# A decoder layer with routed experts: tile 0 loaded and transposed earlier, group 7's scores ahead of group 6's output, and the merged changes at the start, in the routing stretch and at the end

## The chip, the cores and the metric

The kernel runs on one core of one Trainium2 chip. The metric is the device time of the program in microseconds (us), taken several times. One execution was also profiled; its span, from the first to the last instruction, is a little shorter than its device time. Engines are called TensorE (PE in the profile, with PEld for its weight loads), VectorE (DVE), ScalarE (ACT), GpSimd (POOL) and SyncE (SP), which here only issues transfers.

## What is computed

The input x is 32 sequences of 128 rows of 128 values. Three residual steps follow each other. All arithmetic is float32; products are split by the kernel into a high and a low part where it needs that.

```python
x = x + bank(layernorm(x))       # scores = h @ k.T (1024 keys), scaled by their norm over the keys, gelu, @ v
x = x + cross(layernorm(x), ctx) # softmax attention over 77 context rows per sequence, with Wq, Wk, Wv and biases
x = x + experts(layernorm(x))    # rms norm, 8 gate logits, softmax, best 2 of 8 experts, weights normed to 1;
                                 # each expert: (silu(h @ w1.T) * (h @ w3.T)) @ w2.T with 448 hidden columns
```

## The kernel before

The 32 sequences are 8 groups of 4 tiles (GT = 4, W = 512 rows a group). The first part runs over the groups as a software pipeline written out by hand: in iteration i TensorE computes the scores of group i with the 1024 keys, eight chunks of 128 (`bank_rows`, `bank_values`), and between the chunks one step each of the cross attention of group i-1 (`attn_rows`, `attn_keys`, `attn_bias`, `attn_scores`, `attn_vals`) and of group i-2 (`attn_probs`, `attn_out`, `router_rows`, `router_logits`). Every engine has its own list of the same steps, and every list is executed in its order. Ahead of it, in iteration -1, stand the Gram matrix of the keys (`bank_gram`: key products, two copies by ScalarE, two more products), the centring of the transposed keys, idle products (`stay_busy`) and the projection, norm and transposition of group 0.

The second part is the experts. Rows are routed in three rounds (groups 0 to 2, 3 and 4, 5 to 7). VectorE picks two experts for each row and computes each row's place (`choose`, `next_rows`, `rows_of`), TensorE counts (`route`), GpSimd scatters the normed rows to memory by indirect transfers (`send`), in which rows of one expert lie together, and `stage_parts` and `stage_table` make the list of tiles: 71 tiles of 128 rows, each of one expert. SP loads tile n into one of 11 buffers (`load`); these lie over the buffers of xT, which the first part still uses. TensorE transposes the rows (`rows_T`), multiplies by the two halves of the first weights (`up`), transposes the gated result of the tile before and multiplies that of three tiles before by the second weights (`turn_and_down`). A sum of two halves of the output bank is made by VectorE (`sum_y`) into one of 3 buffers, and GpSimd scatters it to memory. Until `sum_y` of a tile has run, TensorE can't start the next output (`y_copied`). The lists `places` say beside which tile each step of the routing of round 2, and of the remaining attention of the last two groups, stands: 2n ahead of the second `up` of tile n on TensorE and ahead of `gated_rows` on VectorE, 2n + 1 after it.

In between stands the hand-over, written out by hand: TensorE runs the remaining attention steps of groups 6 (`prev`) and 7 (`last`) and the first tile. VectorE and ScalarE have lists of their own for it.

At the end the outputs are read back group by group (`results`) once their tiles are stored, and added to the residual: groups 0 to 5 by GpSimd (`combine`, two adds a group, one beside each tile from tile step COMBINE on, ahead of the later outputs in its queue), groups 6 and 7 by VectorE after the last tile.

## Time and profile before

| | us |
|---|---|
| median of 3 runs (lowest, highest) | 404.85 (403.16, 406.72) |
| profiled execution, device time | 402.21 |
| its span | 400.5 |
| TensorE busy in the span | 359.5 |
| VectorE, ScalarE, GpSimd busy | 270.9, 229.6, 207.8 |

Times in the profile are from the start of the span. A line gives an instruction's start and length, its engine, its line in the kernel, what it writes and reads, and in brackets how long its engine was idle before it and what ended that. The products of TensorE are pipelined, so their lengths overlap; the distance of two starts is what a product costs in a row of them.

### The profile page before, as it was taken

Reading aid. Unit: us, or ns where it says so; the run is one execution under the profiler, and the core shown is the slowest. Engines: PE = TensorE matmul, PEld = TensorE weight load, DVE = VectorE, ACT = ScalarE, POOL = GpSimd, SP = SyncE. Lnnn points to the kernel's source line nnn. Section 1 sums busy time; section 2 is a strip of 40 time slices with the busy share of each in tenths; the row PEclk is TensorE's granted clock in tenths of the full one; section 3 lists DMA queues with packets and bytes.
Section 4 is the critical chain, followed back from the end, with each engine's and each line's share of the span. In section 5 each row is a group of like instructions: output and inputs, shape, how many; then the busy total and the mean of one; then the engine's idle time right before and its main releaser. Section 6 shows DMA issues by size and latency. Waiting matters only on the chain.

```text
span 400.5 us, 8120 instructions
## 1 busy us (share of the span) xinstructions
PE 359.5 (90%) x2154; PEld 292.0 (73%) x2154; DVE 270.9 (68%) x881; ACT 229.6 (57%) x570; POOL 207.8 (52%) x222
## 2 busy tenths in 40 slices
PE   4899999999998999978857799999999999999930
PEld 3666657676766776757746598999999999999820
DVE  1233233835369827776779888888888888888832
ACT  1253686877777676555836555555555555555510
POOL 2141454642423586466782577777433333349980
PEclk9999999999999999998989899999999999999985
DMA  7742323321210111103211124242311112256724
GB/s 204 213 138 73 104 85 114 116 72 44 74 42 2 37 44 47 34 27 82 67 49 40 55 73 122 82 119 79 85 54 54 55 54 56 54 148 178 223 84 159
DMA packets 31866, 34.46 MB, mean 86 GB/s; under 512 B 5088, under 2 KB 24672, under 8 KB 31824
## 3 DMA queue, kind: packets, MB, share of 16 engines
q1 hardware_dynamic: 27504, 25.02, 22.4%
q0 software_dynamic: 4320, 8.92, 6.6%
q8 instruction: 21, 0.34, 0.4%
q14 instruction: 21, 0.17, 0.1%
HBM read 21.92 MB, written 12.01 MB: 85 GB/s over the span
## 4 chain that ended last, share of the span: by engine, by line
PE 66%; DVE 9%; POOL 8%; DMA 6%; ACT 5%; issue 4%; SPq 1%; POOLq 0%; DVEq 0%; ACTq 0%
PE s L410 25%; PE o_acc L427 12%; PE gb L635 6%; POOL yrows L1382 3%; PE tb L632 3%; PE gb L638 2%; PE vb L632 2%; POOL xa L1373 2%; DMA hk<-yrows 2%; DMA hk<-kT 2%; PE ab L632 2%; POOL xa L1376 2%; PE o_acc L608 2%; PE qb L481 1%; PE gb L436 1%
## 5 line engine op out<-in xcount | busy, mean ns | idle before, releaser
L1382 POOL DMA_INDIRECT yrows<-ysb,xT_s x71 | 68.4, 963 | 65.4 <-DVE ysb L1192 56.4
L635 PE MATMUL gb<-w,turned_hi 128*128 x284 | 90.3, 365 | 1.4 <-DVE ysb L1192 1.4
L1320 POOL DMA_INDIRECT hrows<-hk,pos x64 | 62.4, 975 | 19.4 <-issue 18.2
L427 PE MATMUL o_acc<-shared,vN_s 128*128 128x512 f32 x128 | 65.7, 605 | 0.0
L694 ACT ACTIVATE shared<-s 128x512 f32<-128x512 f32 x64 | 37.5, 596 | 48.8 <-PE s L410 48.7
L410 PE MATMUL s<-w_hi,hT_hi 128*128 x142 | 59.4, 418 | 2.2 <-ACT silu L827 1.1
L635 PEld LDWEIGHTS gb<-w,turned_hi 128*128 128x128 f32 x284 | 56.6, 199 | 6.0 <-issue 1.8
L410 PE MATMUL s<-w_lo,hT_hi 128*128 x142 | 52.7, 371 | 0.0
L410 PE MATMUL s<-w_hi,hT_lo 128*128 x142 | 52.6, 371 | 0.0
L410 PE MATMUL s<-turned_hi,kT_hi 128*128 128x512 f32 x64 | 48.0, 750 | 0.3 <-DVE turned_lo L893 0.3
L1173 DVE SCALAR_TENSOR_TENSOR shared<-silu,xT_s,s 128x448 f32<-128x448 f32 x71 | 47.7, 672 | 0.3
L638 PE MATMUL gb<-w,turned_lo 128*128 x213 | 47.9, 225 | 0.0
L638 PEld LDWEIGHTS gb<-w,turned_lo 128*128 128x128 f32 x213 | 41.1, 193 | 0.0
L827 ACT ACTIVATE silu<-s 128x448 f32<-128x448 f32 x71 | 38.0, 536 | 0.1
L822 ACT ACTIVATE hT_hi<-o_acc,rms_s 128x128 fp32r<-128x128 f32 x71 | 26.0, 367 | 20.3 <-PE o_acc L608 20.2
L1192 DVE TENSOR_REDUCE ysb<-gb 128x128 f32<-128x256 f32 x71 | 30.1, 425 | 9.6 <-PE gb L635 3.2
L410 PEld LDWEIGHTS s<-w_hi,hT_hi 128*128 128x128 f32 x142 | 27.5, 194 | 7.9 <-issue 3.8
L632 PE MATMUL tb<-ident,shared 128*128 128x128 f32 x104 | 29.1, 284 | 3.3 <-DVE ysb L1192 3.3
L1273 POOL TENSOR_TENSOR rn<-nsq,neghalf 128x4 f32<-128x4 f32 x8 | 8.2, 1020 | 45.5 <-DVE nsq L887 45.5
L632 PE MATMUL vb<-ident,shared 128*128 128x128 f32 x104 | 28.8, 282 | 2.5 <-DVE ysb L1192 2.5
L1178 DVE SCALAR_TENSOR_TENSOR hT_lo<-o_acc,rms_s,hT_hi 128x128 fp32r<-128x128 f32 x71 | 24.9, 351 | 7.1 <-ACT hT_hi L822 4.9
L410 PEld LDWEIGHTS s<-w_hi,hT_lo 128*128 128x128 f32 x142 | 27.2, 192 | 2.1
(206 smaller groups left out, 803.6 us busy)
## 6 DMA issues: line engine op xcount, KB each, us to landing
xT_s<-hrows SPq DMA_DIRECT2D x71, 65.0 KB, 1.9
hk<-yrows SPq DMA_DIRECT2D x8, 512.0 KB, 4.5
w_raw<-w13T SPq DMA_DIRECT2D x8, 448.0 KB, 3.5
xT_s<-xT SPq DMA_DIRECT2D x8, 256.0 KB, 4.0
w_raw<-w2T SPq DMA_DIRECT2D x8, 256.0 KB, 3.8
out<-xa SPq DMA_DIRECT2D x8, 256.0 KB
cT<-ctxT SPq DMA_DIRECT2D x8, 154.0 KB, 3.2
yrows<-ysb,xT_s POOLq DMA_INDIRECT x71
```

Of the source, the lines that this page charges most:

```text
L410: mm = nc.tensor.matmul(dst, left[a], right[b], start=(k == 0), stop=(k == 2))
L427: nc.tensor.matmul(obank[:], vN_s[:, c, :], gated[:, c % 2, :], start=(c == 0), stop=(c == NC - 1)).then_inc(s["av_done"], 1)
L632: t = nc.tensor.transpose(act_bank(m)[0:width, c * P:(c + 1) * P], act_s[:, m % FU, c * P:c * P + width], ident[:])
L635: mm = nc.tensor.matmul(gbank[:, 0:2 * P], turned_hi[:, u, c * P:(c + 1) * P], w2_2[:, bass.ds(at_c, 2 * P)], start=(c == 0), stop=(c == IW))
L638: nc.tensor.matmul(gbank[:, 0:P], turned_lo[:, u, c * P:(c + 1) * P], w2_2[:, bass.ds(at_c, P)], start=False, stop=False)
L694: nc.scalar.activation(gated[:, c % 2, :], sbank[c % 2][:], ACT.Gelu).then_inc(s["gelu_done"], 1)
L822: nc.scalar.activation(hT_hi[:, n % FU, :], obank[:, 0:P], ACT.Copy, scale=rms_s[:]).then_inc(s["hT_hi_ready"], 1)
L827: nc.scalar.activation(silu[:], sbank[0][:, 0:I], ACT.Silu).then_inc(s["silu_done"], 1)
L1173: V.scalar_tensor_tensor(out=act_s[:, n % FU, :], in0=silu[:], scalar=hrow[:, n % RING, D + 1:D + 2], in1=sbank[1][:, 0:I], op0=ALU.mult, ...
L1192: V.tensor_reduce(ysb[:, n % FU, :], gbank[:, 0:2 * P].rearrange("p (k d) -> p d k", k=2), AX.X, ALU.add).then_inc(s["y_copied"], 1)
L1320: G.indirect_dma_start(hrows, bass.IndirectOffsetOnAxis(pos[k][:, t:t + 1], 0), kept[:, t // GT % HB, t % GT, k, :], None).then_inc(sent[t ...
L1382: G.indirect_dma_start(yrows, bass.IndirectOffsetOnAxis(hrow[:, m % RING, D:D + 1].bitcast(U32), 0), ysb[:, m % FU, :], None).then_inc(y_f ...
```

## The change

At the start SP issues group 0's transfers ahead of the transposed keys. TensorE runs the Gram chain first and centres the keys after the projection of group 0, into two banks, each half released by itself; ScalarE and VectorE take the first half ahead of, the second after the copies of group 0's transposed rows. Six idle products stand in the place of eleven.

In the hand-over SP waits for seven groups' first sums only, which frees the buffer of group 6 under tiles 0 to 2, and for the eighth ahead of tile 3. TensorE transposes tile 0 at the head of the remaining attention steps; group 7's scores stand ahead of group 6's output, and group 6's router rows after tile 0's products. ScalarE and VectorE take tile 0's copies earlier in their lists.

In the first 10 tiles both halves of the output are accumulated in one bank range, with three products of 128 columns in the place of one of 256 and one of 128, and ScalarE copies the result. Output buffers are 6. The counting of round 2 and the routing steps behind it stand later in the lists. The list of round 2's tiles has three parts (up to group 5, group 6, group 7) in the place of two.

At the end GpSimd adds groups 0 to 4 and starts one tile step earlier, VectorE adds groups 5 to 7; group 6 is read when its tiles are stored, group 7 in two halves.

```diff
+POOL_GROUPS = 5
+SUMMED = 10
...
+YB = 6
...
-        COMBINE = EARLY + LAG + 3
+        COMBINE = EARLY + LAG + 2
...
@@ -290,9 +305,9 @@
             for h in range(2):
                 chunks = slice(h * NC // 2, (h + 1) * NC // 2)
                 sp.dma_start(kN_s[:, chunks, :], k_rows[:, chunks, :]).then_inc(s["k_in"] if h == 0 else s["k_rest_in"], 16)
-            sp.dma_start(kT_s, kT).then_inc(s["kT_in"], 16)
             load_xT(0)
             load_x(0, 1, s["x0_in"])
+            sp.dma_start(kT_s, kT).then_inc(s["kT_in"], 16)
             load_x(1, 2, s["x1_in"])
             sp.dma_start(vN_s[:], vN.rearrange("(c p) d -> p c d", p=P)).then_inc(s["v_in"], 16)
             load_xT(1)
...
-            sp.wait_ge(s["x1T_ready"], NG)
+                for u in range(YB):
+                    sp.wait_ge(y_free[u], 16 * len(range(u, end, YB)))
+
+
+            sp.wait_ge(s["x1T_ready"], NG - 1)
             sp.wait_ge(s["stage_ready"], 1)
             for g in ROUNDS[0]:
                 sp.wait_ge(sent[g], SENT)
             for n in range(TILES):
+                if n == FREED_FIRST:
+                    sp.wait_ge(s["x1T_ready"], NG)
...
-                if EARLY + RING <= n < EARLY + RING + HB:
+                if EARLY + RING <= n < EARLY + RING + 3:
                     results(n - EARLY - RING)
-            for g in range(HB, DONE_EARLY):
-                sp.wait_ge(combined[g - HB], 1)
+            for g in range(3, DONE_EARLY):
+                sp.wait_ge(combined[g - 3], 1)
                 results(g)
-            for g in range(DONE_EARLY - HB):
-                store(g)
-            for g in range(DONE_EARLY - HB, DONE_EARLY):
+                store(g - 3)
+            tiles_stored(NEXT)
+            sp.wait_ge(combined[DONE_EARLY - 3], 1)
+            results(DONE_EARLY)
+            for g in range(DONE_EARLY - 3, POOL_GROUPS):
                 store(g)
             tiles_stored(TILES)
-            for g in range(DONE_EARLY, NG):
-                results(g)
-            for g in range(DONE_EARLY, NG):
+            for h in range(2):
+                sp.dma_start(last_got(h), yrows[0:YT, :].rearrange("(p t k) d -> p t k d", t=NT, k=2)[:, last_rows(h), :, :]).then_inc(
+                    y_in[last] if h == 0 else y_half_in, 16)
+            for g in range(POOL_GROUPS, DONE_EARLY + 1):
                 store(g)
-            sp.wait_ge(s["stored"], 16 * NG)
+            for h in range(2):
+                sp.wait_ge(combined[last], h + 1)
+                sp.dma_start(out[last_rows(h)].rearrange("b t d -> t b d"), xa[:, last_rows(h), :]).then_inc(s["stored"], 16)
+            sp.wait_ge(s["stored"], 16 * (NG + 1))
...
+                if i == 0 and c in (0, NC // 2):
+                    pe.wait_ge(s["kT_ready"], 1 + c // (NC // 2))
...
-            IDLE = {1: 11, 5: 5}
+            IDLE = {1: 6, 5: 5}
...
                 mm.then_inc(s["gram_done"], 1)
-                pe.wait_ge(s["kT_in"], 16)
                 pe.wait_ge(s["setup_ready"], 1)
-                for c in range(2):
-                    mm = nc.tensor.matmul(sbank[c][:], centre[:], kT_s[:, c * W:(c + 1) * W], start=True, stop=True)
-                mm.then_inc(s["kc_centred"], 1)
                 pe.wait_ge(s["gram_a_ready"], 1)
                 nc.tensor.matmul(gbank[:, P:2 * P], gram_a[:], centre[:], start=True, stop=True).then_inc(s["gram_c"], 1)
                 pe.wait_ge(s["gram_b_ready"], 1)
                 nc.tensor.matmul(gbank[:, 2 * P:3 * P], centre[:], gram_b[:], start=True, stop=True).then_inc(s["gram_cc"], 1)
+
+            def bank_keys():
+
+                pe.wait_ge(s["kT_in"], 16)
+                for c in range(2):
+                    nc.tensor.matmul(keys_bank[c][:], centre[:], kT_s[:, c * W:(c + 1) * W], start=True, stop=True).then_inc(s["kc_centred"], 1)
...
+                    if i == FIRST and c == 1:
+                        bank_keys()
...
+                    if there(d) and d < SUMMED:
+                        nc.tensor.matmul(gbank[:, 0:P], turned_hi[:, u, c * P:(c + 1) * P], w2_2[:, bass.ds(at_c, P)],
+                                         start=(c == 0), stop=False)
+                        mm = nc.tensor.matmul(gbank[:, 0:P], turned_hi[:, u, c * P:(c + 1) * P], w2_2[:, bass.ds(at_c + P, P)],
+                                              start=False, stop=(c == IW))
+                        if c < IW:
+                            nc.tensor.matmul(gbank[:, 0:P], turned_lo[:, u, c * P:(c + 1) * P], w2_2[:, bass.ds(at_c, P)],
+                                             start=False, stop=False)
+                    elif there(d):
...
-                      9: [(route, 2)]}
+                      12: [(route, 2)]}
...
-            for step, g in ((attn_probs, prev), (attn_keys, last), (attn_rows, last), (attn_bias, last), (attn_out, prev)):
-                step(g)
             fetch(0)
+            pe.wait_ge(s["x1T_ready"], NG)
             rows_T(0)
-            for step, g in ((attn_scores, last), (router_rows, prev)):
+            for step, g in ((attn_probs, prev), (attn_keys, last), (attn_rows, last), (attn_bias, last), (attn_scores, last), (attn_out, prev)):
                 step(g)
             pe.wait_ge(s["kb_ready"], NG)
             pe.wait_ge(s["w_split"], 2 * E)
-            pe.wait_ge(s["w2_zeroed"], 1)
             pe.wait_ge(s["hT_ready"], 1)
             up(0, number(number_reg[0]), 0, sbank[0], 0, s["a_done"])
             up(0, number(number_reg[0]), 1, sbank[1], 0, s["g_done"])
+            router_rows(prev)
             attn_vals(last)
...
+            def keys_hi(c):
+                act.wait_ge(s["kc_centred"], c + 1)
+                nc.scalar.copy(kT_hi[:, c * W:(c + 1) * W], keys_bank[c][:]).then_inc(s["kT_hi_ready"], 1)
...
-                    act.wait_ge(s["kc_centred"], 1)
-                    for c in range(2):
-                        nc.scalar.copy(kT_hi[:, c * W:(c + 1) * W], sbank[c][:]).then_inc(s["kT_hi_ready"], 1)
+                    keys_hi(0)
                     normed(0)
                     copy_hnT(0)
+                    keys_hi(1)
                     return
...
+            rows_hi(0)
             for step, g in ((copy_pT, prev), (keys, last), (key_bias, last)):
                 step(g)
-            rows_hi(0)
...
+            def copy_y(n):
+                act.wait_ge(s["y_done"], n + 1)
+                wait(act, y_free[n % YB], 16 * (n // YB))
+                nc.scalar.copy(ysb[:, n % YB, :], gbank[:, 0:P]).then_inc(s["y_copied"], 1)
+
             def tile(n):
+                if 0 <= n - LAG - 1 < SUMMED:
+                    copy_y(n - LAG - 1)
...
-                    link(V.tensor_tensor(early[:], carry[:], run[:, :, DONE_EARLY * GT - a - 1], ALU.add))
-                link(V.tensor_tensor(carry[:], carry[:], run[:, :, n - 1], ALU.add))
+                    for k, g in enumerate((DONE_EARLY, DONE_EARLY + 1, NG)):
+                        link(V.tensor_tensor(ends[:, k * E:(k + 1) * E], carry[:], run[:, :, g * GT - a - 1], ALU.add))
+                else:
+                    link(V.tensor_tensor(carry[:], carry[:], run[:, :, n - 1], ALU.add))
 
             def rows_of(r):
...
+                    whole_tiles(ends[:, :], P - 1)
+                    V.tensor_tensor(avail[:, E:3 * E], full[:, E:3 * E], full[:, 0:2 * E], ALU.subtract)
                 else:
-                    V.tensor_copy(pad_at[:], carry[:])
-                    V.tensor_tensor(avail[:, 0:E], limit[:], taken[:, 0:E], ALU.subtract)
-                    link(V.tensor_tensor(avail[:, E:2 * E], full[:], limit[:], ALU.subtract))
-                link(V.tensor_tensor_scan(starts[:, 1:parts + 1], ones2E[:, 0:parts], avail[:, 0:parts], 0.0, ALU.mult, ALU.add))
+                    whole_tiles(carry[:, :], 0)
+                link(V.tensor_tensor(avail[:, 0:E], full[:, 0:E], taken[:, 0:E], ALU.subtract))
+                link(V.tensor_tensor_scan(starts[:, 1:parts + 1], ones3E[:, 0:parts], avail[:, 0:parts], 0.0, ALU.mult, ALU.add))
                 link(V.tensor_tensor(base[:, 0:E], taken[:, 0:E], starts[:, 0:E], ALU.subtract))
                 if q == 2:
-                    link(V.tensor_tensor(base[:, E:2 * E], limit[:], starts[:, E:2 * E], ALU.subtract))
...
                     def keys_lo(c):
                         dve.wait_ge(s["kT_hi_ready"], c + 1)
-                        V.tensor_tensor(kT_lo[:, c * W:(c + 1) * W], sbank[c][:], kT_hi[:, c * W:(c + 1) * W].bitcast(F32),
+                        V.tensor_tensor(kT_lo[:, c * W:(c + 1) * W], keys_bank[c][:], kT_hi[:, c * W:(c + 1) * W].bitcast(F32),
                                         ALU.subtract).then_inc(s["kT_ready"], 1)
...
+                    copy_hnT(0)
                     keys_lo(1)
-                    copy_hnT(0)
...
             def sum_y(n):
                 dve.wait_ge(s["y_done"], n + 1)
-                wait(dve, y_free[n % FU], 16 * (n // FU))
-                V.tensor_reduce(ysb[:, n % FU, :], gbank[:, 0:2 * P].rearrange("p (k d) -> p d k", k=2), AX.X, ALU.add).then_inc(s["y_copied"], 1)
-
-            for step, g in ((add_bank, last), (norm2, last), (add_attn, prev)):
+                wait(dve, y_free[n % YB], 16 * (n // YB))
+                V.tensor_reduce(ysb[:, n % YB, :], gbank[:, 0:2 * P].rearrange("p (k d) -> p d k", k=2), AX.X, ALU.add).then_inc(s["y_copied"], 1)
+
+            for step, g in ((add_bank, last), (norm2, last)):
                 step(g)
             rows_lo(0)
+            add_attn(prev)
...
-                      11: [(copy_counts, 2), (next_rows, 2)],
-                      13: [(rows_of, 2)],
-                      14: [(mix_weights, 2)],
-                      16: [(stage_taken, 1)],
-                      17: [(stage_parts, 2)],
-                      19: [(stage_table, 2)]}
+                      12: [(stage_taken, 1)],
+                      13: [(copy_counts, 2), (next_rows, 2)],
+                      15: [(rows_of, 2)],
+                      16: [(mix_weights, 2)],
+                      18: [(stage_parts, 2)],
+                      20: [(stage_table, 2)]}
 
             def tile(n):
-                if there(n - LAG - 1):
+                if there(n - LAG - 1) and n - LAG - 1 >= SUMMED:
...
-            for g in range(DONE_EARLY, NG):
+            for g in range(POOL_GROUPS, DONE_EARLY + 1):
                 dve.wait_ge(y_in[g], 16)
                 tl = slice(g * GT, (g + 1) * GT)
                 link(V.tensor_tensor(xa[:, tl, :], xa[:, tl, :], got(g)[:, :, 0, :], ALU.add))
                 V.tensor_tensor(xa[:, tl, :], xa[:, tl, :], got(g)[:, :, 1, :], ALU.add).then_inc(combined[g], 1)
+            for h in range(2):
+                dve.wait_ge(y_in[last] if h == 0 else y_half_in, 16)
+                tl = last_rows(h)
+                link(V.tensor_tensor(xa[:, tl, :], xa[:, tl, :], last_got(h)[:, :, 0, :], ALU.add))
+                V.tensor_tensor(xa[:, tl, :], xa[:, tl, :], last_got(h)[:, :, 1, :], ALU.add).then_inc(combined[last], 1)
...
                     pool.wait_ge(s["y_copied"], m + 1)
                     G.indirect_dma_start(yrows, bass.IndirectOffsetOnAxis(hrow[:, m % RING, D:D + 1].bitcast(U32), 0),
...
-                if 0 <= n - COMBINE < 2 * DONE_EARLY:
+                if 0 <= n - COMBINE < 2 * POOL_GROUPS:
```

## Rows read from the trace of the kernel before

**Rows 1.** windows: busy us (instructions) of PE, PEld, DVE, ACT, POOL; PEclk, DMA, GB/s.

```profile
176.60:190.80 14.20, 10.06 (x61) 8.58 (x61) 8.53 (x40) 8.07 (x26) 9.20 (x10) 0.88 0.29 74
200.80:234.00 33.20, 24.57 (x144) 20.89 (x145) 27.74 (x101) 16.16 (x44) 18.40 (x20) 0.90 0.17 47
386.50:400.50 14.00, 0.00 (x0) 0.00 (x0) 2.68 (x4) 0.00 (x0) 2.82 (x3) 0.55 0.45 145
```

**Rows 2.** timeline of the start, TensorE and ScalarE.

```profile
7.77 0.27 ACT L796 COPY stream<-gb 128x128 f32<-128x128 f32 x1 [5.69 <-PE gb L541]
9.12 3.62 PE L546 MATMUL s<-hk,centre 128*128 128x512 f32 x4 [1.38 <-DMA hk<-kT]
12.99 0.27 ACT L798 COPY stream<-gb 128x128 f32<-128x128 f32 x1 [4.95 <-PE gb L549]
14.15 1.16 PE L436 MATMUL gb<-gram,xT_s 128*128 128x128 f32 x8 [0.35 <-ACT gram L800]
18.41 0.66 PE L404 MATMUL tb<-ident,hn 128*128 128x128 f32 x4 [0.64 <-ACT hn L699]
20.47 0.51 PE L410 MATMUL s<-turned_hi,kT_hi 128*128 128x512 f32 x1 [0.28 <-DVE turned_lo L893]
```

**Rows 3.** timeline, issue of group 0's rows; DMA view, KB and us to landing.

```profile
2.86 0.98 SPq L279 DMA_DIRECT2D xa<-x  x2
...
xa<-x SPq DMA_DIRECT2D x2, 256.0 KB, 8.0
```

**Rows 4.** chain that ended last, from 172 to 192: start, length, what.

```profile
178.86 2.38 DMA hrows<-hk,pos
182.01 1.76 DMA xT_s<-hrows
183.81 0.33 PE o_acc L608
190.80 0.87 PE s L410 x3
```

**Rows 5.** timeline of the hand-over, TensorE and VectorE.

```profile
178.86 0.63 PE L404 MATMUL vb<-ident,probs 128*77 128x128 f32 x4 [2.22 <-DVE probs L928]
180.85 1.35 PE L466 MATMUL gb<-cT,u_s 128*128 128x308 f32 x2
183.98 1.02 PE L481 MATMUL qb<-mkeys,stream 128*128 128x77 f32 x8
185.04 0.91 DVE L916 SCALAR_TENSOR_TENSOR negsc<-qb,rstd,raw 128x77 f32<-128x77 f32 x4
```

**Rows 6.** windows, one of three slow stretches (others from 207.0 and 227.45).

```profile
179.65:183.05 3.40, 3.40 (x13) 2.63 (x12) 1.44 (x9) 1.40 (x3) 0.52 (x2) 0.51 0.07 21
```

**Rows 7.** waits of TensorE, 200.8 to 234: total us, count, longest.

```profile
PE tb L632 <- DVE ysb L1192: 3.3, 2, 2.2
PE qb L530 <- DVE chosen L1009: 2.6, 1, 2.6
```

**Rows 8.** waits of VectorE, 200.8 to 234.

```profile
DVE hT_lo L1178 <- ACT hT_hi L822: 3.0, 2, 2.0
```

**Rows 9.** windows of line L1192 alone, the sums of an output.

```profile
200.80:234.00 33.20, 3.38 (x8) 0.90 0.17 47
```

**Rows 10.** timeline, TensorE's output step: starts of its turns.

```profile
198.72 0.27 PE L632 MATMUL tb<-ident,shared 128*128 128x128 f32 x1
199.01 0.29 PE L632 MATMUL tb<-ident,shared 128*128 128x128 f32 x1
```

**Rows 11.** timeline of the end, GpSimd and VectorE.

```profile
358.92 1.29 POOL L1373 TENSOR_TENSOR xa<-xa,hk 128x512 f32<-128x512 f32 x1 [1.23 <-DMA hk<-yrows]
...
386.12 1.27 POOL L1376 TENSOR_TENSOR xa<-xa,hk 128x512 f32<-128x512 f32 x1
388.84 0.96 POOL L1382 DMA_INDIRECT yrows<-ysb,xT_s  x1 [0.30 <-issue]
...
394.95 0.69 DVE L1237 TENSOR_TENSOR xa<-xa,hk 128x512 f32<-128x512 f32 x1 [8.48 <-DMA hk<-yrows]
```

More of the change, by code:

```diff
@@ L166, in decoder_kernel @@
         at_i, carry, taken = sb("at_i", [P, E + 1], I32), sb("carry", [P, E]), sb("taken", [P, E + 1])
-        count_i, full_i = sb("count_i", [P, E], I32), sb("full_i", [P, E], I32)
-        early = sb("early", [P, E])
-        full, limit = sb("full", [P, E]), sb("limit", [P, E])
-        avail, starts = sb("avail", [P, 2 * E]), sb("starts", [P, 2 * E + 1])
-        base, step_to, room = sb("base", [P, 2 * E + 1]), sb("step_to", [P, 2 * E]), sb("room", [P, E])
-        past, steps_past = sb("past", [P, 2 * E]), sb("steps_past", [P, 2 * E])
-        owner, wrap, moved = sb("owner", [P, 1]), sb("wrap", [P, 1]), sb("moved", [P, 1])
+        count_i, full_i = sb("count_i", [P, 3 * E], I32), sb("full_i", [P, 3 * E], I32)
+        ends = sb("ends", [P, 3 * E])
+        full = sb("full", [P, 3 * E])
+        avail, starts = sb("avail", [P, 3 * E]), sb("starts", [P, 3 * E + 1])
+        base, step_to, room = sb("base", [P, 3 * E + 1]), sb("step_to", [P, 3 * E]), sb("room", [P, E])
+        past, steps_past = sb("past", [P, 3 * E]), sb("steps_past", [P, 3 * E])
+        owner, wrap, moved = sb("owner", [P, 1]), [sb(f"wrap{k}", [P, 1]) for k in range(2)], sb("moved", [P, 1])
         expert, tile_at = sb("expert", [P, len(COUNTS)], I32), sb("tile_at", [P, len(COUNTS)], I32)
@@ L208, in decoder_kernel @@
         hrow_in = [sem(f"hrow_in{u}") for u in range(RING)]
-        y_free = [sem(f"y_free{u}") for u in range(FU)]
+        y_free = [sem(f"y_free{u}") for u in range(YB)]
         sent = [sem(f"sent{g}") for g in range(NG)]
         y_in = [sem(f"y_in{g}") for g in range(NG)]
+        y_half_in = sem("y_half_in")
         combined = [sem(f"combined{g}") for g in range(NG)]
@@ L230, in decoder_kernel @@
         last, prev = NG - 1, NG - 2
-        assert LAG == FU
+        FREED_FIRST = W // R
+        assert LAG == FU and prev % XB == 0 and last % XB == 1
         ACT_ROWS = prev
@@ L269, in got, with last_rows, last_got @@
             return hk[:, at:at + GT * 2 * D].rearrange("p (t k d) -> p t k d", t=GT, k=2)
+        def last_rows(h):
+            return slice(last * GT + h * GT // 2, last * GT + (h + 1) * GT // 2)
+        def last_got(h):
+            return got(last)[:, h * GT // 2:(h + 1) * GT // 2, :, :]
         kept = hk[:, :].rearrange("p (g t k r) -> p g t k r", g=HB, t=GT, k=2)
@@ L354, in tiles_stored @@
             def tiles_stored(end):
-                for u in range(FU):
-                    sp.wait_ge(y_free[u], 16 * len(range(u, end, FU)))
-            sp.wait_ge(s["x1T_ready"], NG)
+                for u in range(YB):
+                    sp.wait_ge(y_free[u], 16 * len(range(u, end, YB)))
+            sp.wait_ge(s["x1T_ready"], NG - 1)
             sp.wait_ge(s["stage_ready"], 1)
@@ L1057, in mix_weights, with whole_tiles @@
                 t.then_inc(s["weights_ready"], 1)
-            def whole_tiles(dst, ends, plus):
-                link(V.tensor_scalar(count_i[:], ends[:], float(plus), None, ALU.add))
-                link(V.tensor_scalar(full_i[:], count_i[:], int(math.log2(P)), None, ALU.arith_shift_right))
-                link(V.tensor_copy(dst[:], full_i[:]))
+            def whole_tiles(upto, plus):
+                n = upto.shape[1]
+                link(V.tensor_scalar(count_i[:, 0:n], upto, float(plus), None, ALU.add))
+                link(V.tensor_scalar(full_i[:, 0:n], count_i[:, 0:n], int(math.log2(P)), None, ALU.arith_shift_right))
+                link(V.tensor_copy(full[:, 0:n], full_i[:, 0:n]))
@@ L1065, in stage_parts @@
             def stage_parts(q):
[L1067 to L1068 removed]
+                parts = 3 * E if q == 2 else E
                 if q == 2:
[L1070 to L1076 removed]
@@ L1396, in _ @@
                     send(rows[2], 1 + (n % 8 == 0))
-                if 0 <= n - COMBINE < 2 * DONE_EARLY:
+                if 0 <= n - COMBINE < 2 * POOL_GROUPS:
                     combine(*divmod(n - COMBINE, 2))
-            for n in range(TILES + LAG + 1, COMBINE + 2 * DONE_EARLY):
+            for n in range(TILES + LAG + 1, COMBINE + 2 * POOL_GROUPS):
                 combine(*divmod(n - COMBINE, 2))
```

33 lines of the change are left out of this document (17 added, 16 removed).

## The prediction

> **What bounds the kernel now.** I read the busy table by stage first, to see which engine holds which stretch [rows 1]. Three stretches have room. In the hand-over from attention to experts (176.6 to 190.8) no engine is full and TensorE is busy 10.06 of 14.20 us. In the first expert tiles, beside the routing of round 2 (200.8 to 234.0), VectorE is busiest, 27.74 of 33.20 us, and TensorE's clock averages 0.90. In the last 14 us TensorE does nothing. Between 234 and 386 TensorE is busy throughout, one tile in 2.47 us (GpSimd's adds, one beside each tile, are 27.20 apart over eleven tiles [rows 11]), and the change adds nothing there that lasts.
>
> The chain of waits says what sets the hand-over [rows 4]. It runs through GpSimd's last scatter of round 0 at 178.86, its landing 2.38 us later, SP's load of tile 0 at 182.01, the landing, and TensorE's transposition of tile 0 at 183.81. So the scatter releases the load, not the end of group 7's attention. From there the chain goes by group 7's scores (183.98), its shifted scores on VectorE (185.04) and the exponentials to tile 1's first products at 190.80 [rows 4, 5].
>
> The start is another chain [rows 2]: TensorE waits for the transposed keys, centres both halves for 3.62 us, and only then goes on with the Gram chain, which opens the projection of group 0 at 14.15. The first scores stand at 20.47.
>
> **The change part by part, start.** The Gram chain no longer stands behind the keys. Its first copy ends at 8.04 [rows 2]; one small product (0.6: the second copy came 0.25 after the end of the passes over the keys at 12.74, and 0.35 went from a copy to the next product) brings the second copy to about 8.6, and from second copy to projection is 1.16, so the projection starts at 9.8 instead of 14.15. Before 12.5 TensorE runs slowly: four passes of 512 columns over the keys take 3.62 [rows 2], or 0.22 to 0.23 for 128 columns, where the projection's eight passes of 128 columns take 0.145 each. I read that as the lower and the higher of the clock's two levels, 1.2 and 2.4 GHz. At the lower one the projection lasts 1.75 and the keys could start at 11.6. They must also have landed: their transfer, issued fifth now, takes the place of group 0's rows, which were issued at 2.86 and needed 8.0 us, so about 10.9 [rows 3]. It is just in time. Two slow and two fast passes end at 14.2, six idle products instead of eleven take 1.4, and the transposition of group 0 begins at 15.6 where it was 18.41; from there to the first scores is 2.06 as before [rows 2]. Gain 2.8. Bounds: 1.4 if keys land at 12.3, 4.1 if TensorE is fast from 11. The halved key copies lie beside this on ScalarE and VectorE. Nothing downstream takes the gain back: the attention stage runs on TensorE and no wait on a transfer ends late in it.
>
> **Hand-over.** Loading tile 0 already when group 6's buffer is free removes nothing, since the scatter releases the load after that [rows 4]; the sends are untouched. What the reordering adds is a wait at the head of TensorE's queue. Queued behind the transposition, until 183.81, are now the transposed probabilities of group 6 (they ran at 178.86), group 7's keys, rows and bias (180.85) and group 6's output. From the first of these to the end of the bias took about 2.6 at half clock [rows 5, 6], and the bias waits inside for ScalarE's copy of the keys, itself now behind tile 0's copy and the probabilities' copy. So group 7's scores start at about 184.1 + 3.0 = 187.1 instead of 183.98, and group 6's output follows 0.9 later. Its sum comes to VectorE before group 7's shift, and VectorE also waits first for group 7's row statistics: the shift starts at about 189.8 instead of 185.04 [rows 5]. From shift to tile 1's first products the steps are the same (5.76 in the old trace), with the keeping of group 6's rows now late too, 0.3 more: 195.8 against 190.80. Loss 5.0. With TensorE at full speed behind the wait I get 4.2; with one more slow stretch, 6.7. I take 5.0, because a shorter idle time, 2.2 us, already brought a slow stretch of 3.4 us here [rows 6], and this one lasts from 176.6 to 183.8.
>
> **Routing stretch.** For eight tiles VectorE is a single chain: 33.2 us are 27.74 of work, 3.0 of waiting for a copy behind TensorE, and small gaps [rows 1, 8]. The 3.0 are TensorE's: the counting product waited 2.6 for the choice and blocked the tile behind it [rows 7]. It now stands three places later, when the choice is long made, so they go. Eight sums of an output, 3.38 [rows 9], leave VectorE; ScalarE copies instead, an estimated 0.3 each from its copies of 128x128 (0.27), and ScalarE is busy only 16.16 of 33.2. That also frees TensorE: its 3.3 us of waiting for two of these sums was for the routing steps ahead of them [rows 7]. The three-part table adds three small operations and saves three conversions: nothing. Gain on VectorE 3.0 + 3.4 = 6.4. TensorE pays: each of the first ten tiles has four weight loads and products more. Transposition, wide and narrow product take 0.29 to 0.31 together [rows 10], so about 0.10 for each, 0.41 a tile; it lies in TensorE's idle time except in the last two or three, 1.0. And when VectorE is 6.4 early, TensorE, still one tile's output behind, is the bound for the last 0.4 of it. Net gain 5.0; between 3.0 (a slow stretch stays) and 6.4.
>
> The Trainium skill, "TensorE: Matmul & The Clock Gate", section "Back-to-back issue gap", gives 56 ns for an isolated product of 128 columns and about 81 ns for a stream with weight loads. By it a tile would pay 0.22 to 0.33 instead of 0.41, and the sum would be 0.2 to 0.5 better; the rows of this trace say 0.10 each, which I keep.
>
> The later routing moves round 2's sends back by one tile on GpSimd, ahead of queued output rows. Six output buffers instead of three take that up; I cost it at nothing, and up to 1 if the cover fails.
>
> **End.** GpSimd's twelve adds follow each other every 2.47 us, and the last output row leaves at 388.84, after TensorE ended [rows 11]. Two adds leave, but the first still starts when group 0's results have landed, now with one more output row behind it. Counting: ten slots, the last add at 381.2, one output row at 382.6 and four more at 1.29 each, so the last leaves at 387.8; 388.7 if group 3's results, issued after the last tile loads now, hold an add up. I take 388.2. After it came landing and read-back to the first add at 394.95 (6.1 us), four adds of 0.69 one after another to 397.7, and store and end at 400.5 [rows 11]. Group 6 is read early and its adds run before; the last group comes in halves. Read-back 5.3 to 6.0, adds of the second half 0.7 after it, a half store an estimated 2.5, 0.7 for stores of groups 5 and 6 that now run beside: end at about 398.2. Gain 2.3; bounds 0.9 and 3.4.
>
> The Trainium skill, "DMA: Bandwidth & Descriptors", section "Rules for kernel authors", speaks against halves: two transfers share the same 16 engines, so one full transfer serves as well. By it the second half lands when the whole would have, and the gain would be about 1.5.
>
> **Sum.** -2.8 + 5.0 - 5.0 - 2.3 = -5.1. The profiled execution took 402.21 with a span of 400.5, so 397.1 on its scale. It lies 2.6 below the median of the runs, 404.85; on the median's scale I predict 399.8.
>
> **Rivals.** Each is given on the median's scale.
> (a) The transposition first costs nothing, because tile 0 lands as soon as group 6's buffer is free. The order of SP's code would allow it; the scatter at 178.86 speaks against. Time 404.85 - 2.8 - 5.0 - 2.3 = 394.8.
> (b) The routing stretch keeps its length, because ScalarE's copies stand ahead of its other work and so hold the same tiles: -2.8 + 5.0 - 1.0 - 2.3, 403.8. For it: TensorE still waits for that copy. Against: ScalarE is idle half the time [rows 1].
> (c) Slower: the clock. After 7 us of waiting TensorE starts the chain slowly, waits 2 us again for group 7's exponentials, and falls again. Each such stretch is 3.4 us at half speed, up to 1.7 us lost [rows 6]. With two more at the hand-over the loss is 8.4, and with two in the routing stretch the gain there is 1.6: -2.8 + 8.4 - 1.6 - 2.3 = +1.7, 406.5. It decides from the third extra stretch on. Against: with the sums gone the gaps that I find in the routing stretch are about 1 us.
>
> **How the numbers follow.** My forecast 0.58, (a) 0.14, (b) 0.20, (c) 0.08. The forecast's own bounds are 397 to 402.5. The range for eight in ten takes in (a) at its upper side and (b): 395.5 to 404.0. One per cent, 4.05 us, is about what a measurement of this kernel tells from no change, so the limits are 400.8 and 408.9. Of the forecast about four fifths lie below 400.8, of (a) all: faster 0.60. (b), the rest and most of (c): same 0.36. Slower 0.04.
>
> **What the changed profile would show.** Start: first scores at about 17.7, the Gram copy's release at about 9.8. Hand-over: the scatter still releases tile 0's load, TensorE idle until its transposition, group 7's scores about 3 us after it, and some 12 us from transposition to tile 1's first products (7.0 before). Routing: no wait of TensorE for the choice, at most one slow stretch, and about 5 us less from there to the steady tiles. End: last output row to last instruction about 10 us (11.7 before). I am wrong if the load of tile 0 is issued earlier relative to the last scatter, if TensorE fills the wait, or if ScalarE's new copies end the waits of TensorE.

## The result and the profile after

The changed kernel takes 401.09 us (median of 20 runs, 399.89 to 403.15), the kernel before 403.8 (20 runs, 400.6 to 408.74); the ratio is 0.9954, 95% interval 0.9932 to 0.9977, so 0.9 to 2.7 us faster. Ratios, here and below, leave out slow runs, over 1.5% above their kernel's fastest (here six of the kernel before), which the medians include. The forecast was 5.05 faster; measured are 1.9 by the ratio and 2.7 between the medians. The time lies in the stated range and the sign is right, but the gain is far smaller than forecast. The profiled execution took 401.71 with a span of 400.0, only 0.5 below the one before: that one (402.21) was quick for its kernel. What follows compares the two profiled executions, term by term; since they differ by 1.4 to 2.2 us less than the runs do, the terms together are off by about as much.

The columns of this table are distances between starts in the timeline: from the span's start to the last four value products of group 7; from there to tile 4's transposition (the hand-over); to tile 16's (the routing); to tile 68's; and to the end.

| | to last values | hand-over | routing | tiles 16 to 68 | end | span |
|---|---|---|---|---|---|---|
| before | 174.68 | 23.31 | 44.55 | 128.33 | 29.63 | 400.5 |
| changed | 171.67 | 31.86 | 39.72 | 128.54 | 28.21 | 400.0 |
| difference | -3.01 | +8.55 | -4.83 | +0.21 | -1.42 | -0.5 |
| forecast | -2.8 | +5.0 | -5.0 | 0 | -2.3 | -5.1 |

Start, timeline of TensorE in the changed kernel, for [rows 2]:

```profile
9.95 1.16 PE L461 MATMUL gb<-gram,xT_s 128*128 128x128 f32 x8 [0.35 <-ACT gram L841]
10.95 1.02 PE L578 MATMUL s<-hk,centre 128*128 128x512 f32 x2
14.20 0.66 PE L427 MATMUL tb<-ident,hn 128*128 128x128 f32 x4
16.26 0.50 PE L433 MATMUL s<-turned_hi,kT_hi 128*128 128x512 f32 x1 [0.28 <-DVE turned_lo L940]
```

The projection starts at 9.95 (forecast 9.8), and the first scores are 4.21 early, because TensorE was quick from 9.95 on here: two of the four passes over the keys take 0.85 (10.95 to 11.80), where all four took 3.62 before. The chain that ended last shows what took 1.2 of it back: ScalarE stands in its order at the split of the first expert's weights, whose transfer landed at 22.10, and group 1's norm comes behind that.

```profile
16.61 5.49 DMA w_raw<-w2T
...
23.98 1.27 ACT hn L736 x4
```

Hand-over, the same view, for [rows 4] (start, length, what):

```profile
175.83 2.28 DMA hrows<-hk,pos
178.87 1.80 DMA xT_s<-hrows
```

The scatter still releases the load. Timeline of TensorE, for [rows 5], and the shift on VectorE:

```profile
180.81 0.45 PE L637 MATMUL o_acc<-ident,xT_s 128*128 128x128 f32 x1 [7.18 <-DMA xT_s<-hrows]
181.04 1.06 PE L427 MATMUL vb<-ident,probs 128*77 128x128 f32 x4
183.78 1.35 PE L491 MATMUL gb<-cT,u_s 128*128 128x308 f32 x2
184.93 1.49 PE L506 MATMUL qb<-mkeys,stream 128*128 128x77 f32 x8
188.06 0.91 DVE L963 SCALAR_TENSOR_TENSOR negsc<-qb,rstd,raw 128x77 f32<-128x77 f32 x4
191.98 0.63 PE L427 MATMUL vb<-ident,probs 128*77 128x128 f32 x4 [1.99 <-DVE probs L975]
193.83 0.74 PE L433 MATMUL s<-w_hi,hT_hi 128*128 x1
...
203.53 0.27 PE L637 MATMUL o_acc<-ident,xT_s 128*128 128x128 f32 x1
```

Read the brackets: 7.18 us idle ahead of the transposition, then 1.99 for group 7's exponentials. The windows (busy time of PE, PEld, DVE, ACT, POOL, then granted clock, DMA share and GB/s) show what followed each. The first two rows are the hand-over and the routing, the last two parts of the hand-over:

```profile
171.67:203.53 31.86, 22.31 (x111) 18.75 (x111) 15.00 (x62) 16.67 (x45) 17.49 (x20) 0.73 0.19 55
203.53:243.25 39.72, 36.23 (x262) 32.62 (x261) 34.30 (x120) 24.53 (x73) 24.69 (x27) 1.00 0.19 57
181.00:185.00 4.00, 4.00 (x14) 3.03 (x14) 0.94 (x5) 1.47 (x3) 0.00 (x0) 0.50 0.31 72
192.40:199.40 7.00, 7.00 (x31) 6.42 (x30) 3.54 (x16) 4.11 (x11) 5.58 (x7) 0.53 0.12 40
```

The same two stretches of the kernel before:

```profile
174.68:197.99 23.31, 18.76 (x111) 15.28 (x111) 15.22 (x62) 16.64 (x45) 15.87 (x18) 0.93 0.27 71
197.99:242.54 44.55, 35.14 (x222) 30.52 (x221) 38.02 (x130) 22.72 (x63) 27.13 (x30) 0.92 0.19 55
```

In the hand-over the same 111 products take 3.55 us more of TensorE, and it is idle for 5.0 more. In the routing VectorE has 3.72 less work, TensorE 1.09 more, and the clock is full.

End, GpSimd and VectorE, for [rows 11]:

```profile
359.60 1.30 POOL L1429 TENSOR_TENSOR xa<-xa,hk 128x512 f32<-128x512 f32 x1 [3.79 <-DMA hk<-yrows]
...
369.88 1.28 POOL L1429 TENSOR_TENSOR xa<-xa,hk 128x512 f32<-128x512 f32 x1 [0.40 <-DMA hk<-yrows]
...
375.51 1.28 POOL L1429 TENSOR_TENSOR xa<-xa,hk 128x512 f32<-128x512 f32 x1 [0.73 <-DMA hk<-yrows]
...
389.56 1.02 POOL L1438 DMA_INDIRECT yrows<-ysb,xT_s  x1 [0.30 <-issue]
...
394.73 0.43 DVE L1293 TENSOR_TENSOR xa<-xa,hk 128x256 f32<-128x256 f32 x1 [4.98 <-DMA hk<-yrows]
```

GpSimd waits for results at three adds, so its last row leaves at 389.56, no earlier than before. From there to the end it is 10.4 us (forecast 10, before 11.7).

### The profile page after: what moved, and what is told of

The parts are those of the page before. It is cut to its first block, busy times and chain, and to the rows that moved or that the text cites. A ratio compares the mean times of both kernels' runs of the same rounds, so it can differ in the third digit from the quotient of the medians.

```text
span 400.0 us, 8229 instructions
## 1 busy us (share of the span) xinstructions
PE 361.6 (90%) x2184; PEld 296.2 (74%) x2184; DVE 268.7 (67%) x875; ACT 231.7 (58%) x580; POOL 205.4 (51%) x220
## 4 chain that ended last, share of the span: by engine, by line
PE 71%; DVE 11%; ACT 4%; SPq 4%; DMA 4%; issue 3%; POOL 2%; POOLq 0%; DVEq 0%; ACTq 0%
PE s L433 27%; PE o_acc L452 11%; PE gb L673 7%; PE gb L676 3%; PE tb L661 3%; PE vb L661 3%; PE ab L661 2%; PE vb L518 2%; PE o_acc L637 2%; PE qb L506 2%; DMA w_raw<-w2T 1%; PE vb L496 1%; PE qb L533 1%; DVE shared L1223 1%; PE gb L491 1%
## 5 line engine op out<-in xcount | busy, mean ns | idle before, releaser
L673 PE MATMUL gb<-w,turned_hi 128*128 x244 | 77.0, 363 | 1.4 <-DVE ysb L1242 1.4
L1376 POOL DMA_INDIRECT hrows<-hk,pos x64 | 62.4, 975 | 24.6 <-issue 18.2
L673 PEld LDWEIGHTS gb<-w,turned_hi 128*128 128x128 f32 x244 | 48.7, 200 | 5.5 <-issue 1.8
L676 PE MATMUL gb<-w,turned_lo 128*128 x183 | 40.8, 223 | 0.0
L676 PEld LDWEIGHTS gb<-w,turned_lo 128*128 128x128 f32 x183 | 35.2, 192 | 0.0
L1242 DVE TENSOR_REDUCE ysb<-gb 128x128 f32<-128x256 f32 x61 | 25.9, 424 | 8.1 <-PE gb L673 3.1
L1329 POOL TENSOR_TENSOR scales<-t,neghalf 128x8 f32<-128x8 f32 x8 | 13.2, 1656 | 28.3 <-DVE t L991 28.3
```

The costliest lines, as they stand in the source:

```text
L673: mm = nc.tensor.matmul(gbank[:, 0:2 * P], turned_hi[:, u, c * P:(c + 1) * P], w2_2[:, bass.ds(at_c, 2 * P)], start=(c == 0), stop=(c == IW))
L676: nc.tensor.matmul(gbank[:, 0:P], turned_lo[:, u, c * P:(c + 1) * P], w2_2[:, bass.ds(at_c, P)], start=False, stop=False)
L1242: V.tensor_reduce(ysb[:, n % YB, :], gbank[:, 0:2 * P].rearrange("p (k d) -> p d k", k=2), AX.X, ALU.add).then_inc(s["y_copied"], 1)
L1376: G.indirect_dma_start(hrows, bass.IndirectOffsetOnAxis(pos[k][:, t:t + 1], 0), kept[:, t // GT % HB, t % GT, k, :], None).then_inc(sent[t ...
```

## The experiments

Ratios are to the kernel before, timed on the same chip in the same session, with 95% intervals (its medians are 404.76, 402.55 and 402.65 in the three sessions). The sessions were on different chips, and the changed kernel was timed apart from them (403.8), so between sessions a difference of ratios tells more than one of medians. A point is 1% of the time, some 4 us.

**The order taken back.** `order_undone` has the old order in all four lists:

```diff
-            fetch(0)
-            pe.wait_ge(s["x1T_ready"], NG)
-            rows_T(0)
-            for step, g in ((attn_probs, prev), (attn_keys, last), (attn_rows, last), (attn_bias, last), (attn_scores, last), (attn_out, prev)):
+            for step, g in ((attn_probs, prev), (attn_keys, last), (attn_rows, last), (attn_bias, last), (attn_out, prev)):
                 step(g)
+            fetch(0)
+            rows_T(0)
+            for step, g in ((attn_scores, last), (router_rows, prev)):
...
-            rows_hi(0)
             for step, g in ((copy_pT, prev), (keys, last), (key_bias, last)):
                 step(g)
+            rows_hi(0)
...
```

> The merged kernel with the hand-over's order as before on TensorE, ScalarE, VectorE and SyncE. Theory W (the wait at the head of TensorE's queue and the half clock behind it cost 8.5 us from the last scatter to tile 4): about 8 us below the changed kernel, 393, tile 1's first products about 3 us ahead of those of the kernel before. Rival R (the routing behind has its own due time, so that what the hand-over gives is lost again by tile 16): 397 to 400, with tile 16 less than 3 us ahead of the changed kernel's.

395.51 us, 0.9776 (0.9722 to 0.983). Theory W in the main: the order costs 5.6 us between the medians and 1.8 points, some 7 us, between the ratios; in the profiles the hand-over is 27.04 instead of 31.86 and the routing is as long as in the changed kernel, so R falls.

```profile
171.87:198.91 27.04, 21.77 (x111) 18.16 (x111) 15.29 (x62) 16.80 (x45) 18.41 (x20) 0.81 0.26 69
198.91:238.67 39.76, 36.21 (x261) 32.54 (x260) 34.32 (x120) 24.57 (x73) 23.76 (x26) 1.00 0.19 54
```

But 8 was too much: 3.7 of the 8.55 stay with the old order in this execution, and tile 1's first products came 1.6 ahead of those of the kernel before (189.25), not 3. Its timeline and two windows say where:

```profile
176.05 0.63 PE L425 MATMUL vb<-ident,probs 128*77 128x128 f32 x4 [2.22 <-DVE probs L973]
...
180.95 0.33 PE L635 MATMUL o_acc<-ident,xT_s 128*128 128x128 f32 x1 [1.46 <-DMA xT_s<-hrows]
```

```profile
181.00:185.00 4.00, 4.00 (x21) 3.66 (x22) 3.07 (x16) 2.32 (x10) 2.47 (x3) 0.66 0.52 122
185.00:193.00 8.00, 6.58 (x35) 5.99 (x34) 3.44 (x17) 5.56 (x13) 6.44 (x7) 0.71 0.35 83
```

After the same 2.22 idle TensorE here ran fast to the transposition, stood 1.46 for the load, and ran at half clock for much of the time behind it (mean 0.66 from 181 to 185, 0.71 from 185 to 193). In the kernel before, the half clock came at once [rows 6]; the products that it slowed had to wait for the same load in any case [rows 5].

`first_undone` puts back tile 0's transposition and ScalarE's copy alone; the scores stay ahead of the output:

```diff
+            for step, g in ((attn_probs, prev), (attn_keys, last), (attn_rows, last), (attn_bias, last)):
+                step(g)
             fetch(0)
-            pe.wait_ge(s["x1T_ready"], NG)
             rows_T(0)
+            for step, g in ((attn_scores, last), (attn_out, prev)):
...
```

> The changed kernel, with tile 0's transposition and its copy behind group 7's bias again; group 7's scores stay ahead of group 6's output. Theory W: the transposition's place is nearly the whole price, so 393, within 1 us of the kernel with the whole order undone. Rival O (the scores ahead of the output, which makes group 6's residual late on VectorE, is a good part of it): 396 or more.

397.24 us, 0.9824 (0.9767 to 0.9881); the hand-over is 26.58 in the profile. Not to be told from the whole order undone, and 1.3 of its 1.8 points: the transposition's place is most of the price. The median lies in rival O's range; whether the scores' place costs something too, the intervals leave open.

**The waits filled.** `kept_busy` puts idle products, which compute nothing that is used, into the two waits:

```diff
             pe.wait_ge(s["x1T_ready"], NG)
+            stay_busy(36)
             rows_T(0)
...
-            places = {0: [(attn_probs, last)],
+            places = {0: [(lambda g: stay_busy_on(18), 0), (attn_probs, last)],
```

> The changed kernel, with 36 idle products ahead of tile 0's transposition and 18 ahead of the transposed probabilities of group 7, which fill TensorE's two waits and nothing else. Theory C (of the 8.5 us some 4 are the half clock behind the waits, not the waits): granted clock 1.0 in both stretches, 4 us below the changed kernel, 397. Rival N (the chain behind the waits is set by copies and VectorE, the clock hardly counts): 400.5 to 401.5.

404.04 us, 0.9972 (0.9939 to 1.0004). Neither: the 36 products are 72 passes in the trace, and the filling ran past the wait.

```profile
176.83 9.93 PE L591 MATMUL o_acc<-ident 128*128 128x128 f32 x72 [2.73 <-DVE stream L953]
186.60 0.27 PE L637 MATMUL o_acc<-ident,xT_s 128*128 128x128 f32 x1
```

The transposition is 5.8 later than in the changed kernel, but the hand-over only 1.9 longer (33.79). `kept_busy_short` has 12 and 8:

> As the kernel with both waits filled, with 12 and 8 idle products in the place of 36 and 18 (each is two passes in the trace, and the longer ones ran past the waits). Theory C (half clock behind the waits is some 4 to 5 us of the price): tile 0's transposition at 181 as in the changed kernel, tile 1's first products some 10 us later instead of 13.0, tile 4's rows 17.5 us later instead of 22.7; in all 396 to 397.5. Theory N (the clock hardly counts): 400.5 to 402.

397.2 us, 0.9885 (0.9853 to 0.9916). Theory C. The transposition comes at 181.18, tile 4's 18.2 later, the granted clock is 1.00, and the hand-over lasts 27.15 with tile 0 still transposed first:

```profile
172.19:199.34 27.15, 21.86 (x152) 18.64 (x152) 14.91 (x62) 16.49 (x45) 15.61 (x18) 1.00 0.23 60
```

```profile
181.18 0.33 PE L637 MATMUL o_acc<-ident,xT_s 128*128 128x128 f32 x1 [1.36 <-DMA xT_s<-hrows]
...
192.13 0.47 PE L433 MATMUL s<-w_hi,hT_hi 128*128 x1 [0.42 <-DVE hT_lo L1234]
```

So 4.7 of the 8.55 hang on half clock in these two executions: 2.1 from the transposition to tile 1's products (10.95 instead of 13.02, where C had some 10) and 2.5 from there to tile 4 (7.21 instead of 9.70; 7.19 in the kernel before). In the runs it is less, 0.7 points or 2.8 us.

**The premise made true.** `sends_early` lets four scatters of round 0 go ahead of group 5's third scales:

```diff
-            SENDS = {5: (0, 0, 0, 5), 6: (1, 4, 5, 0), 7: (1, 3, 5, 0)}
+            SENDS = {5: (0, 0, 0, 5), 6: (1, 4, 5, 0), 7: (1, 7, 1, 0)}
```

> The changed kernel, with four of the last five scatters of round 0 ahead of group 5's third scales on GpSimd (7 and 1 in the place of 3 and 5), in a stretch of 5.2 us where it waits. Theory W: the load of tile 0 is released some 5 us earlier, TensorE no longer waits at the head of its list, no slow stretch there: 393 to 394. Rival S (group 7's first sums or the tiles' list then release the load no more than 1 to 2 us earlier, or the scales come late): 398 to 400.

395.03 us, 0.976 (0.9706 to 0.9814). Theory W, though 1 us above its range. TensorE waits for group 7's first sums now, not for the load:

```profile
178.08 0.33 PE L637 MATMUL o_acc<-ident,xT_s 128*128 128x128 f32 x1 [2.73 <-DVE stream L947]
```

The hand-over is 24.41. This execution started late, which put the last values at 173.39 instead of 171.67; its projection and key passes took almost twice as long (1.16 and 1.02 in the changed kernel), though the granted clock from 10 to 16 us reads 1.00:

```profile
10.46 2.08 PE L461 MATMUL gb<-gram,xT_s 128*128 128x128 f32 x8 [0.35 <-ACT gram L841]
12.33 1.91 PE L578 MATMUL s<-hk,centre 128*128 128x512 f32 x2
```

`load_wait_back` adds to it SyncE's old wait, `sp.wait_ge(s["x1T_ready"], NG)` ahead of all loads:

> The changed kernel with the four early scatters, but SyncE's first load waits for all eight groups' first sums as before the change. The forecast has the scatters as what releases the load; once they are early, the sums do: tile 0's transposition 1.5 to 2.5 us later than with the early scatters alone, and the time 396.5 to 397.5 against 395.0. Rival (the load's release does not matter either way): 395.

399.36 us, 0.992 (0.9887 to 0.9953): 4.3 us worse between the medians, 1.6 points between the ratios, more than expected. The wait is back, 5.41 instead of 2.73, and the hand-over is 29.57.

```profile
178.43 0.45 PE L635 MATMUL o_acc<-ident,xT_s 128*128 128x128 f32 x1 [5.41 <-DMA xT_s<-hrows]
```

So the earlier release is worth something once the scatters are early. With late scatters nothing is seen of it: from the last values to the transposition are 9.14 in the changed kernel and 9.08 in `order_undone`, which has the old wait. `order_undone_sends_early` has the same scatters and the old order:

> The merged kernel with the hand-over's order as before, and four scatters of round 0 earlier. Theory W (the new order only loses by the wait for tile 0; once tile 0 is there in time it gains, as it puts group 7's chain ahead): slower than the new order with the early scatters, by 1 to 2 us, 396 to 397. Rival P (the new order loses by its place too, as it puts group 6's probabilities behind the wait for group 7's first sums): faster by 1 to 3 us, 392 to 394.

393.09 us, 0.978 (0.974 to 0.982), hand-over 22.81. The ratio is that of the new order with early scatters (0.976): with tile 0 there in time, neither order is seen to win. The time lies in P's range, but the ratios don't bear it out, and W's 1 to 2 us aren't excluded, so neither theory is shown. What the scatters are worth under the old order stays open too: the hand-over is 4.2 shorter than in `order_undone` and the median 2.4 lower, but the ratios are the same (0.9776 there).

**The routing's two parts**, each undone in the kernel with the old order. `sums_on_vector` is `SUMMED = 0`:

> The merged kernel with the hand-over's order as before, and the first ten outputs as before too: two products less a turn on TensorE and the sums on VectorE. By the forecast's working the sums are 3.4 of VectorE's chain and the products 1.0 on TensorE: tile 16 about 2.5 us later than in the kernel with the order undone, 398. Rival (ScalarE's copies hold the same tiles): within 1 us, 395 to 396.5.

397.83 us, 0.9892 (0.9858 to 0.9926). In the profile tiles 4 to 16 take 40.84 instead of 39.76. TensorE is busy 4.06 less there and VectorE 3.21 more: in this stretch the sums bought 1.1, not 2.5. With the added products TensorE had been busy 36.21 of 39.76; that this is the limit is argued, not tested.

```profile
196.10:236.94 40.84, 32.15 (x221) 27.87 (x220) 37.53 (x130) 23.14 (x63) 25.22 (x28) 1.00 0.19 55
```

The runs say more than 1.1, 2.3 us between the medians and 1.2 points between the ratios, so the size stays open. The rival's "within 1 us" falls: the interval of `order_undone` ends at 0.983 and this one begins at 0.9858. `places_back` takes the old places (counting at 9 on TensorE, the steps behind it at 11 to 19 on VectorE):

> The merged kernel with the hand-over's order as before, and the steps of round 2's routing at their old places on TensorE and VectorE. By the forecast's working TensorE waits for the choice again (2.6 us) and a slow stretch can follow: 2.5 to 3 us later at tile 16, 398 to 398.5. Rival (with the sums gone the choice is made in time and the place does not matter): within 1 us, 395 to 396.5.

398.77 us, 0.9895 (0.9854 to 0.9936), 1.2 points behind the order undone: as expected, tiles 4 to 16 take 42.76, 3.0 more. The waits of TensorE (total, count, longest) show the old stop again:

```profile
PE qb L553 <- DVE chosen L1054: 3.0, 1, 3.0
```

**Towards a better kernel.** `sends_early_busy` fills what is left of both waits; its products go to a bank that nobody reads then:

```diff
+            stay_busy_on(10)
             fetch(0)
             pe.wait_ge(s["x1T_ready"], NG)
...
+            places = {0: [(lambda g: stay_busy_on(8), 0), (attn_probs, last)],
```

> The changed kernel with the four early scatters, and idle products in what is left of TensorE's two waits (10 ahead of the wait for group 7's first sums, 8 ahead of the transposed probabilities). Theory C: the one slow stretch that is left behind the second wait goes, some 2 us off the kernel with the early scatters alone (395.0): 392.5 to 393.5, and 1.0 of the clock from the hand-over on. Rival (the cover is long enough already, the rest is VectorE's chain): 394.5 to 395.5.

392.54 us, 0.9752 (0.9721 to 0.9783). The profile is as C has it, clock 1.00 through the hand-over, which is 22.85; the ratio is not to be told from that without the products.

```profile
171.83:194.68 22.85, 21.13 (x148) 18.29 (x147) 14.83 (x62) 16.50 (x45) 11.83 (x14) 1.00 0.22 59
```

`old_order_early_busy` does the same with the old order, 9 and 4 products, and the early release of the loads:

> The merged kernel with the order as before and the four early scatters, SyncE's first load released by seven groups' sums as in the change, and 9 and 4 idle products ahead of the two transposed probabilities. Theory C: the slow stretch goes (some 2 us), and tile 0's transposition comes 0.8 earlier: 390.5 to 391.5, against 393.1 without. Rival (with tile 0 early the order sets the end, and group 7's chain behind group 6's output is the bound): 393.

393.78 us, 0.9782 (0.9747 to 0.9818). C fails here, and the time is nearer to its rival's: the clock fell behind the filled waits all the same, with no idle time above 0.84 ahead of it in the hand-over, tile 0's transposition came at 179.44 with and without the filling, and later a tile waited 1.96 for its rows.

```profile
186.00:190.00 4.00, 3.29 (x14) 3.08 (x15) 2.46 (x14) 2.84 (x8) 2.98 (x4) 0.67 0.10 33
...
267.10 0.33 PE L637 MATMUL o_acc<-ident,xT_s 128*128 128x128 f32 x1 [1.96 <-DMA xT_s<-hrows]
```

`adds_later` is `sends_early_busy` with GpSimd's adds a tile later, `COMBINE = EARLY + LAG + 3`:

> The kernel of the first run of this call, with GpSimd's adds one tile step later, as before the change. If the adds' early start is what holds up the output rows at the end (GpSimd stands 3.8 us at the first add in the changed kernel), the wait falls to 1.2 to 1.5 and the last rows leave as early or earlier: 0 to 0.5 us faster. Rival (the adds fill GpSimd at the tiles' own pitch, so that a later start is a later end): 1 to 2.5 us slower.

391.69 us, 0.9735 (0.97 to 0.977), the best of all, though not to be told from the run before. First adds of `sends_early_busy` and of this one:

```profile
352.05 1.29 POOL L1435 TENSOR_TENSOR xa<-xa,hk 128x512 f32<-128x512 f32 x1 [4.33 <-DMA hk<-yrows]
```

```profile
351.96 1.29 POOL L1435 TENSOR_TENSOR xa<-xa,hk 128x512 f32<-128x512 f32 x1 [1.39 <-DMA hk<-yrows]
```

The wait shrinks by 2.9 and the last row leaves at 380.06 instead of 380.82: these runs show no gain from starting the adds a step earlier.

## Why the prediction was wrong

**The step that failed is the hand-over's size: "I take 5.0", measured 8.55.** Its mechanism held: the scatter releases the load, everything behind the transposition waits, group 7's scores come late. Tile 1's first products came 6.06 late on the term's own scale (190.80 to 193.83, with the scatter 3.03 early), near its upper bound of 6.7. The term had 4.2 with TensorE at full speed, and 5.0 leave 0.8 for half clock. `kept_busy_short`, at full clock, has 4.0 (10.95 from transposition to tile 1's products, 6.99 in the kernel before), so that part was right, and the half clock took 2.1. A part of it lies in the steps ahead of group 7's scores: I reckoned with 3.0 and they took 3.89 (181.04 to 184.93), while [rows 5] give 3.34 already, with the first 0.8 of it at full clock.

The larger miss came behind tile 1's first products, where the term ended and put nothing. I priced the half clock as one stretch, but the second wait (1.99, for group 7's exponentials) brought a second one, 7.0 us long, where tiles 1 to 3 run: 2.5 from there to tile 4. With the waits filled, these 2.5 and the 2.1 were gone in the profile. That second fall is rival (c)'s, to which I gave 0.08, with 8.4 for the hand-over; (c) was wrong in its other half, since the routing stretch kept its gain.

I also took the hand-over of before as the base for everything that the other merged changes do not touch. The old order in the merged kernel lost 3.7 too, where its half clock came later, behind the load. One execution shows that; in `sums_on_vector` and `places_back` the old order had 24.53 and 27.07, and the 23.31 of the kernel before are one execution, quick for its kernel, so how much of the 3.7 is chance stays open.

**Start**: 2.8 forecast, 3.0 kept. TensorE was quicker than assumed, and "nothing downstream takes the gain back" was wrong: the landing of the first expert's weights took 1.2. I read the slow passes over the keys as the clock's lower level; the granted clock is 1.00 there (9.12 to 12.70 in the kernel before), so the rows show the pace and leave its cause open.

**Routing**: 5.0 forecast, 4.8 measured. The wait for the choice (3.0) is confirmed by putting it back. For the sums I forecast 2.4 net; undoing them gave 1.1 in the trace, 2.3 between the medians and more between the ratios, so whether they were over-priced stays open. The price of TensorE's added products was read rightly (0.41 for each of ten tiles, 4.06 in the window above); see the starts of two turns in the changed kernel, 0.40 apart against 0.29 [rows 10]:

```profile
204.25 0.27 PE L661 MATMUL tb<-ident,shared 128*128 128x128 f32 x1
...
204.65 0.30 PE L661 MATMUL tb<-ident,shared 128*128 128x128 f32 x1
```

That is 0.11 for the added product. The Trainium skill, "TensorE: Matmul & The Clock Gate", section "Back-to-back issue gap", has about 81 ns with weight loads; the trace is above it.

**End**: 2.3 forecast, 1.4 measured, within its bounds. With the adds a step earlier GpSimd stood 3.79 at the first one, with output rows behind it. In the other eleven profiles without a change at the end this stretch is 26.99 to 28.01, 1.6 to 2.6 below before, so most of the term is there. The Trainium skill, "DMA: Bandwidth & Descriptors", section "Rules for kernel authors", advises against two transfers to disjoint halves of the partitions, as both use the same 16 engines; the halves here are of the tiles, each over all partitions. No run here undoes them.

**The sum.** Without the new order the three gains were forecast at 10.1; the kernel with the order undone is 7 to 11 faster by its interval, 9.1 at its middle. By the runs, then, the order costs some 7 us where I had 5.0, and the other three gains together may be about 1 short. Rival (a) fell, as tile 0 was not there when the buffer was free, and (b), as the routing did get shorter; the wrong size lies in the main in the hand-over.

## What to carry to other kernels

Before a step is put at the head of an engine's queue, find what releases its input, and make that earlier first: here four scatters moved on another engine gave back all that the new order had lost. Price a wait on TensorE as the wait and a half clock that may follow it, once for each wait in a row, and ask whether that half clock would still lie ahead of another wait after the change. A gain found in one stretch is not safe from the next: here a landing took 1.2 of the start's 4.2 back.

## What the runs showed of the hardware

TensorE's level after a wait is not the same each time. After 2.22 us idle it fell to half within 0.8 us in the kernel before [rows 5, 6] and stayed fast to the next wait in `order_undone` (granted clock 1.00 from 176.05 to 179.45); after 2.73 idle it stayed at full clock in `sends_early`, as this window shows:

```profile
181.00:185.00 4.00, 4.00 (x33) 3.81 (x32) 2.77 (x12) 0.99 (x4) 3.04 (x3) 1.00 0.38 87
```

In `old_order_early_busy` it fell without any idle time above 0.84 in the hand-over ahead of it.

The start, the same code in all variants, had its first scores between 15.85 and 19.21, and the same hand-over lasted between 24.53 and 27.07. A comparison of two single profiles can so be wrong by some 3 us in either alone.
